# Packing a recommender tower's third-order coefficients into fewer TensorE products

## What was changed

The own-clique coefficients of the first clique are cut in two quads of 32 rows. The first quad goes into rows 96 to 127 of the second clique's `coef_x` (and of `mom_x`), behind its 91 pairs; the second clique's 64 rows and the first clique's second quad make 39 units of 32 rows, packed four to a product: ten products in place of thirteen. The bias coefficient becomes row 91 of the first clique's `coef_x`, against a column of ones in `feat`, and its product and transpose go. The plain rows of the last field ride with the first clique's first-layer product, and `mom_l` needs three groups for four. The second clique's moment products use 96 columns of `feat` for 109. ScalarE copies each first-clique group in six copies for two, each second-clique group in three for two; `copy_ones` becomes one `copy_last`. VectorE's fold ends with two more copies. In tile 0 the transposes behind `EARLY` all stand behind the first 13 products of `contract`; in the last tile `hidden1` stands before the moments, and VectorE's dense sum between its steps for the second clique. The order of some startup steps on VectorE changes too.

```diff
--- before.py
+++ after.py
@@ -42,8 +48,11 @@
     EXT = 2 * C - 1
-    CW = 2 * PAIRS + 1
-    XG = -(-C // QUADS)
+    PB = PAIRS + 1
+    CW = LIN + PAIRS
+    XG = -(-(C - 1) // QUADS)
     CROSS = C * C
@@ -88,24 +97,23 @@
         MX = 2 * (C + 1) * P
-        mom = sb("mom", [P, MX + C * P])
-        mom_x = mom[0:ROWS, 0:MX].rearrange("r (c l s) -> r c l s", c=2, l=C + 1)
-        mom_s = mom[:, MX:MX + C * P].rearrange("r (l s) -> r l s", l=C)
+        mom = sb("mom", [P, MX + PACKS * P])
+        mom_x = mom[:, 0:MX].rearrange("r (c l s) -> r c l s", c=2, l=C + 1)
+        mom_s = mom[:, MX:MX + PACKS * P].rearrange("r (l s) -> r l s", l=PACKS)
         mom_l = sb("mom_l", [P, XG, P])
         coef = sb("coef", [P, FIELDS, CW])
-        stack = sb("stack", [P, C, 2, HALF])
-        coef_s = sb("coef_s", [P, C, P])
-        coef_x = sb("coef_x", [PAIRS, 2, C, P])
+        stack = sb("stack", [P, C * HALF + 4 * PACKS * QUAD])
+        coef_s = sb("coef_s", [P, PACKS, P])
+        coef_x = sb("coef_x", [P, 2, C, P])
         startup = feat[:, 1].rearrange("p c b r -> p (c b r)")
...
         w1_sb = sb("w1_sb", [P, FIELDS, FIELDS])
-        w1s = sb("w1s", [P, CW])
+        w1s = sb("w1s", [P, 2, CW])
         cross = sb("cross", [P, 2, EXT, C])
         cross_l = sb("cross_l", [P, XG * QUADS, 32])
-        bsum = sb("bsum", [P, P])
-        bsumT = sb("bsumT", [P, P])
-        w1T = sb("w1T", [PAIRS, 2, P])
+        w1z = sb("w1z", [P, 2, ROWS])
+        w1T = sb("w1T", [ROWS, 2, P])
         crossT = sb("crossT", [P, XG, P])
@@ -263,19 +272,20 @@
         turn_banks = []
-        turn_banks.append(([w1s[:, c * PAIRS:(c + 1) * PAIRS] for c in range(2)], PAIRS, flat(w1T[:, :, :])))
+        turn_banks.append(([w1z[:, c] for c in range(2)], ROWS, flat(w1T[:, :, :])))
         turn_banks.append(([cross_l[:, g * QUADS:(g + 1) * QUADS, :].rearrange("m j i -> m (j i)")
                             for g in range(XG)], P, flat(crossT[:, :, :])))
-        for c in range(2):
+        for c, n in ((0, PB), (1, P)):
             for l0 in range(0, C, PER_BANK):
                 l1 = min(l0 + PER_BANK, C)
-                turn_banks.append(([coef[:, (1 - c) * C + l, c * PAIRS:(c + 1) * PAIRS] for l in range(l0, l1)], PAIRS,
-                                   flat(coef_x[:, c, l0:l1, :])))
-        for l0 in range(0, C, PER_BANK):
-            l1 = min(l0 + PER_BANK, C)
-            turn_banks.append(([stack[:, l].rearrange("h c r -> h (c r)") for l in range(l0, l1)], P,
-                               flat(coef_s[:, l0:l1, :])))
-        turn_banks.append(([bsum[:, :]], P, bsumT[:, :]))
+                turn_banks.append(([coef[:, (1 - c) * C + l, 0:n] for l in range(l0, l1)], n,
+                                   coef_x[0:n, c, l0:l1, :].rearrange("r l h -> r (l h)")))
+        PACK_ROWS = [min(P, (UNITS - 4 * k) * QUAD) for k in range(PACKS)]
+        packs = [stack[:, C * HALF + k * P:C * HALF + k * P + n] for k, n in enumerate(PACK_ROWS)]
+        for s0 in range(0, PACKS, PER_BANK):
+            s1 = min(s0 + PER_BANK, PACKS)
+            turn_banks.append((packs[s0:s1], P, flat(coef_s[:, s0:s1, :])))
@@ -342,7 +352,7 @@
         FOLDS = 1 + len(fold_rounds)
-        LINS = QUADS + 2
+        LINS = QUADS + 1
         GROUPS = 2 * CHUNKS
@@ -416,25 +427,33 @@
                 samples = lambda ap: ap[:, :, n0:n1].rearrange("r l (b q) -> r l b q", q=QUADS)
-                x0 = ONE if c == 0 else 0
-                nc.scalar.copy(samples(mom_x[:, c]), src[0:ROWS, x0:x0 + C + 1])
-                nc.scalar.copy(samples(mom_s[c * HALF:(c + 1) * HALF]),
-                               src[0:HALF, COL[c]:COL[c] + C]).then_inc(s_mom, 1)
+                if c == 0:
+                    nc.scalar.copy(samples(mom_x[0:ROWS, 0]), src[0:ROWS, ONE:ONE + C + 1])
+                    nc.scalar.copy(samples(mom_x[LIN:P, 1, 0:C]), src[0:QUAD, 0:C])
+                    for l in range(4):
+                        k, q = divmod(2 * C + l, 4)
+                        n = len(range(l, C, 4))
+                        last = nc.scalar.copy(samples(mom_s[q * QUAD:(q + 1) * QUAD, k:k + n]), src[QUAD:HALF, l:C:4])
+                else:
+                    nc.scalar.copy(samples(mom_x[0:LIN, 1]), src[0:LIN, 0:C + 1])
+                    for l in range(2):
+                        n = len(range(l, C, 2))
+                        last = nc.scalar.copy(samples(mom_s[l * HALF:(l + 1) * HALF, 0:n]),
+                                              src[0:HALF, COL[1] + l:COL[1] + C:2])
+                last.then_inc(s_mom, 1)
             def copy_lin(t, j):
                 act.wait_ge(s_mom, GROUPS * t + CHUNKS)
-                n = len(range(j, C, QUADS))
-                nc.scalar.copy(mom_l[32 * j:32 * j + C, 0:n, :],
-                               mom_x[LIN:ROWS, 0, OTHER[0] + j:C + 1:QUADS, :]).then_inc(s_lin, 1)
-            def copy_ones(t, c):
-                act.wait_ge(s_mom, GROUPS * t + CHUNKS * (c + 1))
-                q = 32 * (1 + c)
-                act.wait_ge(s_lin, LINS * t + QUADS + c)
-                nc.scalar.copy(mom_l[q:q + C, XG - 1, :], mom_x[LIN:ROWS, c, ONES[c], :]).then_inc(s_lin, 1)
+                nc.scalar.copy(mom_l[32 * j:32 * j + C, :, :],
+                               mom_x[LIN:ROWS, 0, OTHER[0] + j:OTHER[0] + C - 1:QUADS, :]).then_inc(s_lin, 1)
+            def copy_last(t):
+                act.wait_ge(s_mom, GROUPS * t + CHUNKS)
+                nc.scalar.copy(mom_x[LIN:ROWS, 0, ONES[0], :],
+                               mom_x[LIN:ROWS, 0, OTHER[0] + C - 1, :]).then_inc(s_lin, 1)
             def copy_z(t, n):
@@ -535,7 +553,7 @@
                     copy_moments(t, n)
-                    if t == 0 and n == CHUNKS - 1:
+                    if t == 0 and n == CHUNKS:
                         copy_turned(FIRST, EARLY - 1)
@@ -547,10 +565,9 @@
                         copy_lin(t, n - CHUNKS)
+                copy_last(t)
                 if t == 0:
-                    copy_turned(EARLY, LATE)
-                for c in range(2):
-                    copy_ones(t, c)
+                    copy_turned(EARLY, len(turn_banks))
             copy_z(LAST, 0)
@@ -668,11 +684,16 @@
             dve.wait_ge(s_clear, 1)
-            nc.vector.tensor_copy(cross_l[:, 0:C, 0:C],
-                                  cross[:, 0, WRAP:WRAP + C, :].rearrange("m i l -> m l i")).then_inc(s_w1s, 1)
+            by_l = cross[:, 0, WRAP:WRAP + C, :].rearrange("m i l -> m l i")
+            nc.vector.tensor_copy(cross_l[:, 0:C - 1, 0:C], by_l[:, 0:C - 1]).then_inc(s_w1s, 1)
+            dve.wait_ge(s_w1d, 1)
+            for c in range(2):
+                nc.vector.tensor_copy(w1s[:, c, 0:PAIRS], w1s[:, 1 - c, LIN:CW])
             dve.wait_ge(s_bias, 32)
             nc.vector.tensor_scalar(bias_z[:, :], bias_in[:, :], float(K), None, ALU.mult).then_inc(s_bias_z, 1)
-            nc.vector.tensor_copy(w1s[:, 2 * PAIRS:CW], bias_in[:, 0:1]).then_inc(s_w1s, 1)
+            nc.vector.tensor_copy(w1s[:, :, PAIRS], bias_in[:, 0:1].to_broadcast([P, 2])).then_inc(s_w1s, 1)
+            nc.vector.tensor_copy(w1z[:, 0, LIN:ROWS], by_l[:, C - 1])
+            nc.vector.tensor_copy(w1z[:, :, 0:PAIRS], w1s[:, :, LIN:CW]).then_inc(s_w1z, 1)
             def fields_of(t, c):
@@ -769,6 +791,8 @@
                         add_other(n)
+                if t == LAST:
+                    add_dense(t - 1)
                 repeat_of(t, 1)
@@ -814,32 +838,34 @@
             def fold():
-                rows = lambda c: coef[:, c * C:(c + 1) * C, c * PAIRS:c * PAIRS + HALF]
+                rows = lambda c: coef[:, c * C:(c + 1) * C, LIN:LIN + HALF]
                 for c in range(2):
-                    last = nc.vector.tensor_copy(stack[:, :, c, :], rows(c))
+                    last = nc.vector.tensor_copy(stack[:, c * C * HALF:(c + 1) * C * HALF].rearrange("h (l r) -> h l r", l=C),
+                                                 rows(c))
                 last.then_inc(s_fold, 1)
                 dve.wait_ge(s_fold, 1)
-                found, sums = coef[:, :, :].rearrange("h l r -> h (l r)"), stack[:, :, :, :].rearrange("h l c r -> h (l c r)")
+                found, sums = coef[:, :, :].rearrange("h l r -> h (l r)"), stack
                 for n, blocks in enumerate(fold_rounds):
...
                     for x, y, from1, to1, from2, to2 in blocks:
-                        src, dst = found[:, x:], sums[:, y:]
-                        src = bass.AP(src.tensor, src.offset, [list(src.ap[0]), [C * CW + PAIRS, 2], from1, from2])
-                        dst = bass.AP(dst.tensor, dst.offset, [list(dst.ap[0]), [HALF, 2], to1, to2])
+                        src, dst = found[:, LIN + x:], sums[:, y:]
+                        src = bass.AP(src.tensor, src.offset, [list(src.ap[0]), [C * CW, 2], from1, from2])
+                        dst = bass.AP(dst.tensor, dst.offset, [list(dst.ap[0]), [C * HALF, 2], to1, to2])
```

(94 more changed lines are left out.)

## The computation

```python
def _cin_layer(x_prev, x0, W, b):
    return jnp.einsum('bik,bjk,hij->bhk', x_prev, x0, W) + b[None, :, None]

def _L0_rec_ref(inputs, W1, b1, W2, b2):        # inputs [512, 26, 32]; W [128, 26 or 128, 26]
    x1 = _cin_layer(inputs, inputs, W1, b1)
    x2 = _cin_layer(x1, inputs, W2, b2)
    return jnp.sum(jnp.concatenate([x1, x2], axis=1), axis=-1)

e = jnp.stack([tbl_0[ids[:, 0]], ..., tbl_25[ids[:, 25]]], axis=1)
z = _L0_rec_ref(e, L0_rec_W1, L0_rec_b1, L0_rec_W2, L0_rec_b2)      # [512, 256]
h = jnp.concatenate([z, dense_ctx], axis=1)                         # [512, 272]
h = jnp.maximum(h @ W_top1 + b_top1, 0.0)                           # 512 wide
h = jnp.maximum(h @ W_top2 + b_top2, 0.0)                           # 256 wide
y = h @ W_top3
```

## The kernel as it stood

| | before |
|---|---|
| time, median of 3 runs | 154.79 us (154.69 to 155.46) |
| profiled execution, its own time | 154.76 us |
| its span | 153.0 us |
| granted TensorE clock, mean | 1.0 of full |
| TensorE busy | 145.2 us, 95%, 1292 instructions |
| VectorE busy | 87.6 us, 57%, 209 |
| ScalarE busy | 80.4 us, 53%, 176 |
| GpSimd busy | 84.8 us, 55%, 95 |

### Profiler output for the unedited kernel

The page is one execution under the profiler, slowest core; times in us unless marked ns, Lnnn a source line. Parts: engine busy times, 40 slices in busy tenths (PEclk is TensorE's granted clock), DMA queues, the critical chain, the costliest instruction groups (busy, mean ns, idle before and its releaser), DMA issues.

```text
span 153.0 us, 3279 instructions
## 1 busy us (share of the span) xinstructions
PE 145.2 (95%) x1292; PEld 136.6 (89%) x1292; DVE 87.6 (57%) x209; ACT 80.4 (53%) x176; POOL 84.8 (55%) x95
## 2 busy tenths in 40 slices
PE   6679999996999999999999999999999999999984
PEld 5433899996999999999999999999999999999972
DVE  4799839999999998950097088107908810000020
ACT  8545979624278964046499004649900464880032
POOL 3777777777777777777777777777750000000000
PEclk9999999999999999999999999999999999999999
DMA  3797700100110111001100100110010000000000
GB/s 79 182 290 254 226 13 13 15 13 16 18 14 17 15 13 17 13 13 13 17 13 13 17 13 13 17 15 14 14 17 0 0 0 4 0 0 6 0 0 1
DMA packets 6459, 5.39 MB, mean 35 GB/s; under 512 B 3494, under 2 KB 5914, under 8 KB 6316
## 3 DMA queue, kind: packets, MB, share of 16 engines
q1 hardware_dynamic: 3628, 3.74, 8.3%
q0 software_dynamic: 2816, 1.45, 6.2%
HBM read 5.18 MB, written 0.00 MB: 34 GB/s over the span
## 4 chain that ended last, share of the span: by engine, by line
PE 79%; DVE 13%; ACT 4%; issue 2%; POOL 0%; DVEq 0%; POOLq 0%
PE ring_ps L961 32%; PE z_ps L991 26%; PE h_ps L1046 4%; DVE coef L809 4%; PE h_ps L1060 4%; PE ring_ps L882 3%; ACT diag L472 2%; DVE diag L623 2%; PE h_ps L937 2%; DVE mom L597 1%; PE z_ps L849 1%; PE ring_ps L1060 1%; PE h_ps L1069 1%; PE ring_ps L937 1%; DVE diag L722 1%
## 5 line engine op out<-in xcount | busy, mean ns | idle before, releaser
L399 POOL DMA_INDIRECT rows_sb<-in_tbl_dram,ids_sb x88 | 84.0, 954 | 28.2 <-issue 26.5
L961 PE MATMUL ring_ps<-diag,feat 128*109 128x108 f32 x512 | 52.2, 260 | 0.0
L961 PEld LDWEIGHTS ring_ps<-diag,feat 128*109 128x109 f32 x512 | 50.7, 176 | 0.9 <-issue 0.7
L737 DVE TENSOR_TENSOR feat<-fields_ps,feat 128x2912 f32<-128x2912 f32 (+2 forms) x12 | 25.8, 2174 | 0.2
L420 ACT COPY mom<-ring_ps 109x448 f32<-109x448 f32 x32 | 17.0, 532 | 15.9 <-PE ring_ps L961 15.2
L991 PE MATMUL z_ps<-mom,coef_x 91*128 91x128 f32 x208 | 23.9, 275 | 0.0
L991 PEld LDWEIGHTS z_ps<-mom,coef_x 91*128 91x128 f32 x208 | 23.5, 192 | 0.0
L703 DVE STREAM_TRANSPOSE fields_ps<-rows_sb 128x416 f32<-128x416 f32 (+2 forms) x12 | 4.7, 421 | 27.9 <-DMA rows_sb<-in_tbl_dram,ids_sb 20.6
L750 DVE TENSOR_TENSOR h_sb<-h_ps,dense_h 128x512 f32<-128x512 f32 (+1 forms) x5 | 2.9, 585 | 26.8 <-PE h_ps L1046 26.8
L421 ACT COPY mom<-ring_ps 64x416 f32<-64x416 f32 x32 | 15.9, 498 | 0.2
L444 ACT ACTIVATE z_sb<-z_ps,bias_z 128x128 f32<-128x128 f32 x7 | 2.2, 364 | 22.5 <-PE z_ps L991 22.5
(11 more groups left out here) (131 smaller groups left out, 166.6 us busy)
## 6 DMA issues: line engine op xcount, KB each, us to landing
feat<-in_L_rec_W_dram SPq DMA_DIRECT2D x1, 1664.0 KB
rows_sb<-in_tbl_dram,ids_sb POOLq DMA_INDIRECT x88, 2.4
wt<-in_W_top_dram SPq DMA_DIRECT2D x2, 512.0 KB
diag<-in_tbl_dram SPq DMA_DIRECT2D x4, 112.0 KB
w_sb<-in_L_rec_W_dram SPq DMA_DIRECT2D x1, 338.0 KB, 3.5
diag<-in_tbl_dram SPq DMA_DIRECT2D x4, 13.0 KB
ids_sb<-in_ids_dram SPq DMA_DIRECT2D x1, 52.0 KB, 2.2
dense_in<-in_dense_ctx_dram SPq DMA_DIRECT2D x1, 32.0 KB
```

The source lines that it names most:

```text
L399: nc.gpsimd.indirect_dma_start(rows_sb[:, t, f * K:(f + 1) * K], None, tables[f], bass.IndirectOffsetOnAxis(ap=ids_sb[:, t, f:f + 1], axis ...
L737: nc.vector.tensor_tensor(dst, one.unsqueeze(2).to_broadcast([P, (g1 - g0) * CHUNK, ND, C]), two, ALU.mult).then_inc(s_pairs[c], g1 - g0)
L961: last = nc.tensor.matmul(into[0:ROWS, b, 0:COLS * QUADS], feat[:, t % 2, c, s, 0:ROWS], diag[:, t % 2, s].rearrange("p l q -> p (l q)"), ...
```

## Measured

About level: a run takes 0.4% less time than it did.

The changed kernel takes 154.17 us, median of 10 runs (153.85 to 154.56), against 154.76 us for the kernel before (10 runs): a ratio of 0.996, 95% interval 0.9946 to 0.9973. It is faster, by 0.6 us where 2.8 us were forecast, and the time lies outside the forecast's range.

A forecast was written before the change was run, and what follows sets the result against it. The prediction took TensorE to bound the kernel from the first moments on: 154.8 - 4.5 (products) - 0.55 (transposes) + 1.5 (tile 2) + 0.65 (last tile) = 151.9 us. It predicted 152.0 us, range 150.2 to 154.0.

The forecast's parts named there:

- Five products a tile and five transposes go, 4.5 and 0.55 us: TensorE, all four tiles: 41 contraction products for 46 take 4.5 us off the path, five transposes 0.55 us.
- Narrower weights give nothing: TensorE's moment products: half of them get weights of 96 columns for 109, with no gain expected.
- A first-clique group costs ScalarE 1.9 us: ScalarE's copies: four added 128-element copies at about 0.3 us raise a group from 0.93 to about 1.9 us.
- In tile 0 the moments end no earlier, as ScalarE fills the time that TensorE used to wait: Tile 0: moments end no earlier than before, since ScalarE's copies fill the time in which TensorE used to wait.
- By tile 2 TensorE is about 2.9 us ahead: Tile 2: TensorE, about 2.9 us ahead, would want VectorE's dense sum at 92.5 us.
- In tile 2 the dense sum is late and gives back 1.5 us: Tile 2: VectorE isn't free for the sum until near 94.9 us; its ReLU and longer copies give back about 1.5.
- In the last tile the first hidden layer stands before the moments, waits for z, and bunches the copies: 0.65 us: Last tile: the first hidden layer, placed before the moments, waits for z and bunches ScalarE's copies, costing 0.65 us.
- The strongest way to a slower kernel: Every tile: small copies don't overlap, a first-clique group costs ScalarE 2.5 us, TensorE waits, about 156 us; slower 0.09.

## Looking back

### Why the prediction was right in its sign and wrong in its size

The forecast was 152.0 us (150.2 to 154.0); the kernel took 154.17 us, 0.6 us under the 154.76 before. TensorE's products did shrink by about 5 us, and most of it came back as waits. The main cause is that TensorE, once 1 to 2 us faster, ran into the gathered rows. They come at GpSimd's pace, 88 gathers of 0.94 us and 0.30 between, and nothing of the change speeds them up; in the profiled execution tile 2's even came 1.0 us later than before (89.3 for 88.3 us). With nine gathers of tile 1 left out, so that the rows of tiles 2 and 3 came more than 11 us earlier (the last of them at 104.4 for 116.9 us), and all else as changed the kernel took 152.37 us, 1.8 less (by the profiles, 0.5 us before tile 2's first group and 1.4 in tile 2, whose dense sum no longer came late). About as much went in the last tile, where the new order and the longer copies cost 1.8 us in the profile.

- *Five products a tile and five transposes go, 4.5 and 0.55 us.* Right. A tile's contraction takes 9.19 us for 10.29. Tile 0 as a whole takes 1.4 us less, where these terms give it 1.7.
- *Narrower weights give nothing.* Right: 24 second-clique products, 48 instructions, take 4.71 us for 4.78.
- *A first-clique group costs ScalarE 1.9 us.* Nearly: 2.05 us.
- *In tile 0 the moments end no earlier, as ScalarE fills the time that TensorE used to wait.* Right in the outcome (the stretch from first group to contraction grew by 0.2 us, 16.87 for 16.67), wrong in the engine: TensorE waits 1.54 us for VectorE's features of the second clique.
- *By tile 2 TensorE is about 2.9 us ahead.* This step failed. The forecast's own terms give 2.8 us, a first group of tile 2 at 89.0 us; it came at 90.58, 1.5 us later. It waits for VectorE's first slice of the fields, 1.28 us after the rows, so with rows at 88.3 us it could not have come before 89.6, and with rows at 89.3 not before 90.6. The forecast left this wait out. In six traces of changed kernels with all gathers these rows came at 88.8 to 89.6 us, for 88.3 before; why stays open. On the way, the first moment group began 0.6 us late (35.64 for 35.03 us) and tile 1 followed VectorE, which reached the second clique's features 0.4 us later than before (43.92 for 43.51). VectorE had worked without a pause since it took up its first gathered rows, at 22.22 for 21.68 us. With VectorE's old order of startup steps the kernel took 154.03 us, no measurable difference; tile 2 would have waited for its rows in any case.
- *In tile 2 the dense sum is late and gives back 1.5 us.* The size came true, 1.4 us, and so did the mechanism: with the sum moved ahead of the products the kernel took 153.10 us and tile 2's moment stretch 16.72 us for 18.01. But there was luck in the size. The forecast had the sum wanted at 92.5 and possible at 94.9, 2.4 us apart; it was wanted at 94.1 and began at 95.8, 1.7 us apart.
- *In the last tile the first hidden layer stands before the moments, waits for z, and bunches the copies: 0.65 us.* This term of the sum was mis-sized by the most. It cost 1.8 us: 0.6 waiting for z, 0.7 until group 0 was copied, 0.25 for a later copy, the rest in the overlap of products that each wait breaks off. The term was no larger than the first of these: the copies bunch more than it allowed, as group 0's only begin after hidden layer and group, 3.6 us into the tile (122.12 us). With the layer back behind the first group the kernel took 153.08 us, 1.1 less, and not 1.8, since its last tile then waited for rows too, 0.3 us (0.9 once tile 2's sum was moved as well).

In the profiled execution of 154.56 us the misses sum to 1.5 us up to tile 2 and 1.2 us in the last tile, 2.7 us above the forecast's sum of 151.9; the median of the ten runs lies 0.4 us lower. The strongest way to a slower kernel, a group of 2.5 us on ScalarE, did not come. Without the four short copies of a group in tiles 1 to 3 the kernel took 151.48 us, but that is no separate 2.7 us: they are dear because a delay stands ahead of them, since with the sum early the same copies leave tile 2 within 0.15 us of the 16.57 us that its moment stretch took before the change, and without them the last tile's new order cost 0.6 us and not 1.8.

### What to carry to other kernels

Before counting a gain on the bottleneck engine, take for each stage the time between the arrival of its inputs and its start: here 3.49 us in tile 2 before, of which 1.28 go to VectorE's steps in between, so at most 2.2 us of head start could be used, where the forecast spent 2.8. List every semaphore of the stage's first instruction, also those for data it doesn't seem to need. Two costs that each hide in slack (a late sum, longer copies) can cost 1.4 us when they stand in series; and an order chosen around one wait has to be timed link by link.

### What the runs showed of the hardware

- The gathers are not equally long. Before the change five of those after the first took 1.02 to 1.15 us, after it eight between 8 and 20 us and one at 51 us took 1.07 to 1.20 for a usual 0.94, and the last was issued at 113.71 for 112.78 us. The changed kernel's times spread over 0.7 us (153.85 to 154.56), where nine of the ten before lie within 0.2. The Trainium skill, "SBUF — State Buffer", section "SBUF: two separate sides", says that VectorE in a 2-port mode locks GpSimd out of the ports through which it writes its descriptors. VectorE is busy during the long gathers, but it is so during most of the usual ones too (from 22 to 50 us after the change, all of 0.94 or 0.95 us); that the lock is their cause no run here shows.
- Four ScalarE copies of 32 rows out of PSUM that hold 416 elements per row between them (one of 128, three of 96) took 0.98 us, where one copy of 416 took 0.49: a cut in four doubled the cost.
- A wait that the profile puts down to "issue" was a wait for a semaphore of VectorE: the code has this wait, and the starts came a constant 1.28 us after VectorE took up the rows, eight times over.
- In some profiled executions (four of the changed kernels' seven) the 512-column bf16 products before about 10 to 11 us took nearly twice as long (1.06 us for two instead of 0.59) though the granted clock reads 1.00, the 2.4 GHz level, there. With the dense sum moved and the first hidden layer put back, both at once, the profiled execution showed it and was yet the fastest of that kernel's four (152.16 us).
